# Unit vectors and x turned by VectorE in 32x32 blocks, quads of 16 matmuls by token group, and a 64-row state's term in a linear-attention kernel

### Which function is being tuned?

```python
def _layernorm(x, axis=-1, eps=1e-05):
    m = jnp.mean(x, axis=axis, keepdims=True)
    v = jnp.var(x, axis=axis, keepdims=True)
    return (x - m) / jnp.sqrt(v + eps)

def _features(x, omega, quad_nodes, quad_weights):      # EMBED 256, HEADS 16, HD 16, M 32, R 2
    xn = x / jnp.maximum(jnp.linalg.norm(x, axis=-1, keepdims=True), 1e-12)
    proj = jnp.einsum('bhtd,rhdm->rbhtm', xn, omega)
    s = quad_nodes[:, None, None, None, None]
    arg = jnp.clip(proj * jnp.sqrt(2.0 * jnp.maximum(s, 0.0)) - s, -20.0, 20.0)
    feat = jnp.exp(arg) / np.sqrt(M) * jnp.sqrt(jnp.maximum(quad_weights, 0.0))[:, None, None, None, None]
    return jnp.transpose(feat, (1, 2, 3, 0, 4)).reshape(B, H, T, R * M)

# attention: q, k, v = split(x @ Wqkv + bqkv); qf, kf = _features(q), _features(k)
# chunks of 128 tokens; per chunk, with the state carried over:
    kv_cur = jnp.cumsum(einsum('bhtf,bhtd->bhtfd', k_ch, v_ch), axis=2) + kv_state[:, :, None]
    k_cur = jnp.cumsum(k_ch, axis=2) + k_state[:, :, None]
    ctx = jnp.einsum('bhtf,bhtfd->bhtd', q_ch, kv_cur)
    den = jnp.maximum(jnp.einsum('bhtf,bhtf->bht', q_ch, k_cur), 1e-06)
    out_ch = ctx / den[..., None]
# ... out @ Wout + bout

# MLP: weights are +1 or -1 by k0 (512 x 1024), k1 (1024 x 1024), k2 (1024 x 256)
    h = jnp.concatenate([x, -x], axis=-1)
    h = jax.nn.relu(s0 * conn(k0, h)) * 2
    h = jax.nn.relu(s1 * conn(k1, h)) * 2
    h = s2 * conn(k2, h)

# x is 16 x 512 x 256 float32
    x = _layernorm(x + attention(x))
    x = _layernorm(x + mlp(x))
```

### What does the change do?

x is loaded twice: by token rows as before, for the residual, and in a second layout `xb` in which 32 columns of x lie together (128 bytes), from which VectorE makes `xT` by its transpose in blocks of 32 by 32. Columns and tokens are arranged so that `xT` comes out the same. VectorE also turns the unit vectors in 32x32 blocks, one operation for each of the four token tiles, straight from SBUF to SBUF. As a block transpose leaves each group of 32 tokens on its own 32 rows, a quad is now 16 matmuls of 32 rows by 128 tokens: for each pair j and each token group i one, the latter in four banks. The clip and the exponential write the features with stride. The state's term uses 64 rows of a state without zero halves, with the two heads of a pair in separate banks; each chunk's sum goes to a bank of the ring, ScalarE copies the first, and VectorE adds the later two to the state. The MLP's second tile is no longer split around the transposes.

```diff
+    x_blocks = x.rearrange("b (j t) (k i c) -> b i t k j c", t=32, k=KT, i=4)
...
-        om = sb("om", [P, 2, P])
+        om = sb("om", [P, PAIRS, P])
...
+        xb = sb("xb", [P, KT, T // 32, 32])
...
-        xnT = sb("xnT", [P, 2, 2, T])
+        xnT = sb("xnT", [P, TT, 4, 4, 32])
         feat = sb("feat", [P, PAIRS, 2, T])
-        kf = sb("kf", [P, TT - 1, PAIRS, P])
-
-        state = sb("state", [P, PAIRS, 2, 2 * HD])
+        kf = sb("kf", [P, 2, PAIRS, P])
+
+        state = sb("state", [P, PAIRS, 2 * HD])
...
-        o_ps = ctx.enter_context(nc.psum_tensor("o_ps", [P, 4, P], F32))
-        s_ps = ctx.enter_context(nc.psum_tensor("s_ps", [P, 512], F32))
+        o_ps = [ctx.enter_context(nc.psum_tensor(f"o_ps{odd}", [P, 4, P], F32)) for odd in range(2)]
...
+        def token_block(quad, i):
+            w, half = QUADS[quad]
+            return feat[:, 4 * half:4 * half + 4, w, :].rearrange("p j (t i u) -> p i j t u", i=4, u=32)[:, i]
...
-            sp.dma_start(x_land[:, :, :], x_v[0]).then_inc(x_loaded, 16)
+            for i in range(4):
+                sp.dma_start(xb[32 * i:32 * i + 32, :, :, :], x_blocks[0, i]).then_inc(xb_loaded, 16)
             sp.dma_start(wqkv_sb[:, :, :], wqkv.rearrange("(k p) n -> p k n", p=P)).then_inc(wqkv_loaded, 16)
             sp.dma_start(bqkv_sb[:, :], bqkv.partition_broadcast(P)).then_inc(wqkv_loaded, 16)
 
+            sp.dma_start(x_land[:, :, :], x_v[0]).then_inc(x_loaded, 16)
...
             def load(seq, turned, kept):
+                blocks = x_blocks[bass.ds(seq, 1)].rearrange("o i t k j c -> (o i) t k j c")
+                sp.wait_ge(x_turned, turned)
+                for i in range(4):
+                    sp.dma_start(xb[32 * i:32 * i + 32, :, :, :], blocks[i]).then_inc(xb_loaded, 16)
                 src = x_v[bass.ds(seq, 1)].rearrange("o p t c -> p (o t) c")
-
                 sp.wait_ge(xres_ready, kept)
-                for k in range(KT):
-                    sp.wait_ge(ring_filled[USE_XT + k], turned * TURNS[USE_XT + k] + 1)
                 sp.dma_start(x_land[:, :, :], src).then_inc(x_loaded, 16)
...
                     if a is not None:
-                        for g in range(4):
-                            taken(use_feat(quad, g), a)
-                            act.activation(feat[:, 4 * half + g, w, :], feat[:, 4 * half + g, w, :], ACT.Exp,
+                        for i in range(4):
+                            taken(use_feat(quad, i), a)
+                            act.activation(token_block(quad, i), token_block(quad, i), ACT.Exp,
                                            bias=col(BIAS_K if w else BIAS_Q)).then_inc(feat_ready, 1)
...
-                        act.wait_ge(s_filled, a * (TT - 1) + c + 1)
-                        for hl in range(2):
-                            part = slice(FD * hl, FD * (hl + 1))
-                            act.activation(
-                                state[part, :, hl, :], s_ps[part, 0:PAIRS * 2 * HD].rearrange(
-                                    "p (g c) -> p g c", g=PAIRS), ACT.Copy).then_inc(s_copied, 1)
+                        if c == 0:
+                            n = use_sum(0)
+                            filled(act, n, a)
+                            act.activation(state[:, :, :].rearrange("p g c -> p (g c)"),
+                                           ring[BANK[n]][:, 0:PAIRS * 2 * HD], ACT.Copy
+                                           ).then_inc(ring_drained[BANK[n]], 1)
...
+            def turn_x(a):
+                dve.wait_ge(xb_loaded, (a + 1) * 64)
+                for k in range(KT):
+                    nc.vector.transpose(xT[:, k, :], xb[:, k, :, :].rearrange("p j c -> p (j c)")
+                                        ).then_inc(x_turned, 1)
...
+            def turn_xn(t, a):
+                nc.vector.transpose(xnT[:, t, :, :, :].rearrange("p q j u -> p (q j u)"), xn[:, t, :]
+                                    ).then_inc(xn_turned, 1)
+
+            def turned(tiles, a):
+                for t in tiles:
+                    dve.wait_ge(xn_ready, a * TT - TT // 2 + t + 1)
+                    turn_xn(t, a)
...
+            def grow_state(c, a):
+                n, before = use_sum(c), use_sum(c - 1)
+                filled(dve, n, a)
+                dve.wait_ge(ring_drained[BANK[before]], a * TURNS[BANK[before]] + NTH[before] + 1)
+                flat = state[:, :, :].rearrange("p g c -> p (g c)")
+                tt(flat, ring[BANK[n]][:, 0:PAIRS * 2 * HD], flat, ALU.add).then_inc(ring_drained[BANK[n]], 1)
...
-                if f is not None:
+                if following is not None:
+                    turn_x(following)
+                if f is not None:
+                    if a is not None:
+                        turned(range(2), a)
                     hidden(0, f)
-                if a is not None:
-                    turned(0, 1, a)
-                    turned(1, 1, a)
-                if f is not None:
+                    if a is not None:
+                        turned(range(2, TT), a)
                     hidden(1, f)
                 for quad, (w, half) in enumerate(QUADS):
...
                         if c < TT - 1:
+                            if c:
+                                grow_state(c, a)
                             mask(c + 1, 1, a)
...
-            def turn_in(a):
-                pe.wait_ge(x_loaded, a * 16 + 16)
-                for k in range(KT):
-                    bank_free(USE_XT + k, a)
-                    for t in range(TT):
-                        ins = turn(ring[USE_XT + k][:, t * P:(t + 1) * P], x_land[:, t, k * P:(k + 1) * P],
-                                   ident[:, :])
-                    ins.then_inc(ring_filled[USE_XT + k], 1)
...
-            def turn_xn(w, half, a):
-
-                n = use_turn(w, half)
-                bank_free(n, a)
-                for t in range(TT):
-                    ins = turn(ring[BANK[n]][:, t * P:(t + 1) * P],
-                               xn[:, t, EMBED * w + P * half:EMBED * w + P * (half + 1)], ident[:, :])
-                ins.then_inc(ring_filled[BANK[n]], 1)
-
             def project_quad(quad, a, together):
 
 
                 w, half = QUADS[quad]
-                taken(use_turn(w, half), a)
-                for g in range(4):
-                    if g % together == 0:
-                        for each in range(g, g + together):
-                            bank_free(use_feat(quad, each), a)
-                    n = use_feat(quad, g)
-                    rows = slice(2 * HD * g, 2 * HD * (g + 1))
-                    mm(ring[BANK[n]][:, :], om[rows, half, :], xnT[rows, w, half, :], start=True, stop=True
-                       ).then_inc(ring_filled[BANK[n]], 1)
+                for first in range(0, 4, together):
+                    some = range(first, first + together)
+                    for i in some:
+                        bank_free(use_feat(quad, i), a)
+                    for j in range(4):
+                        for i in some:
+                            n = use_feat(quad, i)
+                            rows = slice(32 * i, 32 * (i + 1))
+                            ins = mm(ring[BANK[n]][:, j * P:(j + 1) * P], om[rows, 4 * half + j, :],
+                                     xnT[rows, :, 2 * w + half, j, :], start=True, stop=True)
+                            if j == 3:
+                                ins.then_inc(ring_filled[BANK[n]], 1)
 
...
-                        ins = mm(o_ps[32 * j:32 * j + 32, 2 * odd + half, :], v[:, c, 4 * half + j, heads],
+                        ins = mm(o_ps[odd][32 * j:32 * j + 32, half, :], v[:, c, 4 * half + j, heads],
                                  probs[:, 2 * half + odd, j, :], start=True, stop=(c == 0))
-                    if c:
-                        for j in range(4):
-                            p = 4 * half + j
-                            ins = mm(o_ps[32 * j:32 * j + 32, 2 * odd + half, :], state[:, p, odd, :],
-                                     feat[:, p, 0, c * P:(c + 1) * P], start=False, stop=True)
+                if c:
+                    for j in range(4):
+                        p = 4 * half + j
+                        for odd in range(2):
+                            part = slice(FD * odd, FD * (odd + 1))
+                            ins = mm(o_ps[odd][32 * j:32 * j + 32, half, :], state[part, p, :],
+                                     feat[part, p, 0, c * P:(c + 1) * P], start=False, stop=True)
                 if half:
                     ins.then_inc(o_filled, 1)
 
             def add_state(c, a):
                 for half in range(2):
                     taken(use_kf(c, half), a)
-                if c:
-                    pe.wait_ge(s_copied, (a * (TT - 1) + c) * 2)
+                n = use_sum(c)
+                bank_free(n, a)
                 for p in range(PAIRS):
                     for hl in range(2):
```

(121 more changed lines are left out.)

13 lines of the change are left out of this document (removed).

### What does the profiler show before the change?

One profiled execution on the slowest core, in us unless ns is written; L12 is line 12 of the kernel. 1 busy time (PEld: TensorE's weight loads), 2 busy tenths in 40 slices (PEclk: granted clock), 3 DMA queues, 4 the chain that ended last, 5 costly groups with the idle time before them and its releaser, 6 DMA issues.

```text
span 1465.3 us, 33389 instructions
## 1 busy us (share of the span) xinstructions
PE 1406.9 (96%) x12928; PEld 876.6 (60%) x12928; DVE 1074.8 (73%) x2397; ACT 585.5 (40%) x1038; POOL 295.1 (20%) x528
## 2 busy tenths in 40 slices
PE   5999999999999999999999999999999999999977
PEld 3655747566574765747566574765747566574744
DVE  6867867778677777867778677777867778687763
ACT  1535352443425435352443425435352443425421
POOL 3330130403104040130403104040130403104010
PEclk8799999999999999999999999999999999999989
DMA  3000000000000000000000000000000000000000
GB/s 110 16 2 15 15 14 0 29 0 14 14 0 29 0 14 14 14 14 0 29 0 14 14 0 29 0 14 14 14 14 0 29 0 14 14 0 16 2 15 15
DMA packets 21971, 20.63 MB, mean 14 GB/s; under 512 B 3257, under 2 KB 21561, under 8 KB 21945
## 3 DMA queue, kind: packets, MB, share of 16 engines
q1 hardware_dynamic: 21536, 20.26, 4.3%
q10 hardware_dynamic: 408, 0.00, 0.0%
HBM read 11.87 MB, written 8.39 MB: 14 GB/s over the span
## 4 chain that ended last, share of the span: by engine, by line
PE 84%; DVE 10%; issue 3%; ACT 2%; DMA 0%; DVEq 0%; SPq 0%
PE fring L920 30%; PE ring L971 9%; PE fring L932 8%; PE ring L878 7%; PE ring L956 5%; PE o_ps L1000 5%; PE ring L1028 4%; PE s_ps L1018 3%; PE ring L981 3%; PE o_ps L1005 3%; PE fring L904 2%; DVE xnT L657 1%; PE o_ps L904 1%; ACT h L409 1%; PE s_ps L904 1%
## 5 line engine op out<-in xcount | busy, mean ns | idle before, releaser
L920 PE MATMUL fring<-h,w 128*128 128x512 f16 x2048 | 467.6, 379 | 0.0
L920 PEld LDWEIGHTS fring<-h,w 128*128 128x128 f16 x2048 | 193.0, 98 | 263.5 <-issue 45.5
L373 POOL TENSOR_TENSOR y<-y,mv 128x512 f32<-128x512 f32 x30 | 31.2, 1041 | 1004.4 <-DVE rs L818 932.0
L478 ACT ACTIVATE feat<-feat,cst 128x512 f32<-128x512 f32 x256 | 184.2, 722 | 109.7 <-DVE feat L778 109.7
L664 DVE TENSOR_TENSOR probs<-ring,causal 128x512 f32<-128x512 f32 x256 | 162.9, 683 | 84.7 <-PE ring L971 84.7
L598 DVE SCALAR_TENSOR_TENSOR h<-fring,h 128x512 f16<-128x512 f32 x192 | 130.7, 687 | 106.8 <-ACT h L409 104.8
L778 DVE TENSOR_SCALAR feat<-ring,cst 128x512 f32<-128x512 f32 x256 | 189.5, 803 | 13.6 <-PE ring L956 13.6
L878 PE MATMUL ring<-wqkv_sb,xT 128*128 128x512 f32 (+1 forms) x512 | 178.8, 499 | 3.3 <-DMA bqkv_sb<-in_bqkv 2.1
L409 ACT ACTIVATE h<-fring 128x512 f16<-128x512 f32 x192 | 113.4, 591 | 89.8 <-PE fring L920 61.5
L971 PE MATMUL ring<-feat 64*128 64x128 f32 x2048 | 147.8, 286 | 0.1
L878 PEld LDWEIGHTS ring<-wqkv_sb,xT 128*128 128x128 f32 x512 | 95.4, 193 | 81.2 <-issue 67.8
(11 more groups left out here) (125 smaller groups left out, 1748.7 us busy)
## 6 DMA issues: line engine op xcount, KB each, us to landing
x_land<-in_x SPq DMA_DIRECT2D x16, 512.0 KB, 3.5
out<-y SPq DMA_DIRECT2D x16, 512.0 KB, 2.9
h<-in_k SPq DMA_DIRECT2D x1, 1024.0 KB, 8.2
wqkv_sb<-in_Wqkv SPq DMA_DIRECT2D x1, 768.0 KB, 6.1
h<-in_k SPq DMA_DIRECT2D x1, 512.0 KB, 6.0
bqkv_sb<-in_bqkv SPq DMA_DIRECT2D x1, 384.0 KB, 6.7
om<-in_omega SPq DMA_DIRECT2D x16, 4.0 KB, 3.6
wout_sb<-in_Wout SPq DMA_DIRECT2D x1, 256.0 KB, 2.9
```

The source lines that it names most:

```text
L478: act.activation(feat[:, 4 * half + g, w, :], feat[:, 4 * half + g, w, :], ACT.Exp, bias=col(BIAS_K if w else BIAS_Q)).then_inc(feat_ready, 1)
L920: ins = mm(fring[n % F_RING][:, :], w1[:, k, m * P:(m + 1) * P], h0[:, k, part, :], start=(k + part == 0), stop=(k == HT - 1 and part == 1))
```

### What were the times without the change?

| what | value |
|---|---|
| median of three, us | 1466.11 (1465.70 to 1466.64) |
| profiled execution, its own time, us | 1467.09 |
| its span, us | 1465.3 |
| mean granted TensorE clock | 0.983 of full speed |
| PE busy | 1406.9 us, 96% of the span, 12928 instructions |
| DVE (VectorE) busy | 1074.8 us, 73% |
| ACT (ScalarE) busy | 585.5 us, 40% |
| POOL (GpSimd) busy | 295.1 us, 20% |
| chain that ended last | PE 84%, DVE 10%, issue 3%, ACT 2% |
| first x load, issue to landing | 3.5 us (median of all 16 x loads) |

### What was expected?

TensorE was taken to set the pace, with a steady period of 88 us. 15 periods x 4.1 = 61 us less, 8 more for the head gave 1413; some 7 for VectorE's load made 1420 us, range 1398 to 1464.

### Did it help?

Faster: a run takes 3.3% less time than it did.

| what | before | after |
|---|---|---|
| median, us | 1465.90 (four runs beside the changed kernel) | 1417.58 (1416.99 to 1418.04) |
| ratio | | 0.967, 95% interval 0.9653 to 0.9687 |
| profiled execution, its own time / span, us | 1467.09 / 1465.3 | 1416.99 / 1415.2 |
| granted TensorE clock | 0.983 | 0.983 |
| PE busy, us | 1406.9 | 1358.8 |

The kernel is 48 us faster, 3.3%. PE has 48 us less of work in 1,152 more instructions, and DVE carries 38 us more.

A forecast was written before the change was run, and what follows sets the result against it.

The forecast's parts named there:

- The transposes: TensorE, per period: eight x transposes removed, 0.87 us; sixteen unit-vector transposes, 1.7 us, and the first quad's 1.0 us wait for copies.
- The quads: TensorE: 32 records of 128 columns replace 8 of 512 (1.07 us); at 32 to 36 ns each about 1.1 us, unchanged.
- The rival that it named: Quads: weight loads do not overlap across row groups, 2.05 us a quad, 59 us back, about 1474 us; chance of slower 0.15.
- The state's term: Attention part on TensorE: same record count, 64-row tiles may overlap in twos, 48 matmuls a period; 0.5 us a period booked.
- VectorE: 3 us net more work a period, close to PE's pace only in attention, a few tenths back there; some 7 us allowed.
- The head: Start of the kernel: x arrives in 4096 pieces of 128 bytes at 47 ns, 12 us against 3.5, so 8 us later.

### Why was the prediction right?

The prediction said 1420 us (1398 to 1464), and 1417.58 was measured. What bounds the kernel, what leaves TensorE and that it comes back nearly one for one were right; three terms of smaller weight were off and nearly cancelled.

**The main cause.** TensorE's own time is nearly the length of a steady period (83.6 us busy of 84.2), and the change takes transposes out of it: 24 of them in each of 14 periods, 16 in the last. Sixteen transposes put back on TensorE alone, with nobody reading them and no copy waiting for them, cost 24.5 us of the 48.3 gained. Turning only x on VectorE gained 10.1 us. The changed kernel with the state's term alone put back to its old form took 1421.25 us, 3 to 4 us more. Per period, these three runs show 1.61, 0.95 and 0.22 us of the 3.73 us gained. The 0.95 us that are left fit the 1.0 us that the first quad waited for the copies of the transposed vectors in the trace before; no run takes that wait out by itself.

**The transposes, right.** It said 0.87 us a period for x, and 1.7 + 1.0 us for the unit vectors with the wait. The traces show 0.87 and 2.76 us. It counted 15 periods for both; only 14 of them turn x, 0.9 us less.

**The quads, right in their price.** It said that 32 records of 128 columns take the 1.07 us of 8 records of 512, because records on different row groups overlap four deep, at 32 to 36 ns. They take 1.10 us, 34 ns each. The rival that it named, 64 ns each because weight loads do not overlap, did not occur. (Its 1474 us for that case are 2 us above its own terms, 1413 + 59.) What makes it work is the order: with the same matmuls sorted by row group, a quad took 2.75 us and the kernel 1516 us, slower than the kernel before. As each row group has its own bank, the runs do not show whether the rows or the banks must change from one matmul to the next. The Trainium skill, page "TensorEngine Tiling (Array Packing)", section Tiling Modes, says that different tiles can execute weight loads and matmuls in parallel; the trace agrees, with 34 ns a record in the interleaved order against 86 in the sorted one.

**The state's term, mis-sized.** It booked 0.5 us a period for 64-row tiles that overlap in twos; 0.15 us came, and 0.22 us by the run with the old form. The faster pace is there: 14 ns a record where the 128-row form took 27. But each of the six half chunks pays some 0.16 us at the passage from 128-row tiles to 64-row tiles, which the run with the state summed twice separates: sixteen more records of the same shape cost only 0.22 us where the first sixteen take 0.38. The prediction left that passage out. Four of the six half chunks gain 0.06 to 0.07 us each; the two of the last chunk stand side by side, pay a passage back as well, and gain nothing (1.9 us before and after). The Trainium skill, page "TensorEngine Tiling (Array Packing)", section Tiling Modes, says that changing the tiling mode drains TensorE; the 0.16 us agrees with such a cost, though no run varies the mode by itself.

**VectorE, too dear.** It kept 7 us for VectorE's new load. VectorE is busy 68 of 84 us now, and the turns stand where it had waited 5.6 us for TensorE; they end 0.8 us before the first quad. Another 1.3 us of turning in that place made a period 0.12 us longer and the kernel 2 to 3.5 us, more than half of it ahead of the first period's first quad. The attention part, in which the prediction feared for VectorE, got shorter by 0.15 us and not longer.

**The head, too dear, and for another reason.** It said 8 us more, from 4096 pieces of 128 bytes at 47 ns. The queue's mean fell to 8.5% x 16 x 1415.2 us / 89632 = 21.5 ns a packet, and each of the load's four parts landed in 3.5 us, as the load in long rows did. The 68,096 packets more took 13 ns each by an estimate from the two shares of the queue, (1925 - 1008) us / 68,096:

```profile
q1 hardware_dynamic: 89632, 28.85, 8.5%
```

VectorE turns x from 7.9 us on, where TensorE began its transposes at 4.6. TensorE's first projection starts at 10.95 us where it started at 8.56, as the four issues of the load occupy SyncE for 3.5 us ahead of the weights; the first period's MLP begins 3.7 us later than before. Here the mean of a queue whose packets had 941 bytes on average was no price for a piece of 128 bytes.

**How they cancel.** 15 periods of 4.1 us were forecast, 61 us less, then 8 us more for the head and 7 for VectorE. By the traces it was 15 periods of 3.73 us, less the 0.9 us of the one that turns no x, 55 us less; then 3.7 us more in the head, 1.2 us more behind the last period's first quad, and nothing that shows for VectorE. Without the 7 us for VectorE the prediction's sum was 1413, 5 us too low; with it, 2 us too high. That closeness is partly luck. Why the tail is 1.2 us longer stays open; with only x turned by VectorE it was already 1.7 us longer.

### What carries over to other kernels?

Where one engine's own time is the period, look for work on it that only moves data, and for a wait of another engine at that very place: VectorE waited 5.6 us for transposes that it could do in 2.6 us itself. Many short matmuls on a quarter of the rows can be as cheap as few long ones if neighbours in the stream lie on different row groups (and here in different banks); sorted by group they cost 2.5 times as much. Read the margin in the timeline too: here 0.8 us were left, and 1.3 us more of VectorE's work overdrew it, at 0.12 us a period.

### What did the runs show of the hardware that was not expected?

- A passage from 128-row tiles to 64-row tiles in TensorE's stream cost about 0.16 us, as much as 11 records of the 64-row form at 14 ns.
- Matmuls of 32 rows by 128 columns in float32 took 34 ns a record in turn over four row groups and 86 ns a record sorted by group; each group wrote to a bank of its own.
- The load of 512 KB in pieces of 128 bytes landed in 3.5 us from each of its four issues, as did the one in 1 KB rows; what it cost was SyncE's time, 0.76 to 0.94 us an issue.
- VectorE's block transpose of 128x512 float32 from SBUF takes 0.68 us, the same as its copy of that size out of PSUM in the kernel before, 0.685 us.
